# Order w, v, k, r, g with more slots, and strips of PE's rows for the mixes' deltas and the decays' projection

**Profile.** The page is one execution under the profiler, slowest core; times in us unless marked ns, Lnnn a source line. Parts: engine busy times, 40 slices in busy tenths (PEclk is TensorE's granted clock), DMA queues, the critical chain, the costliest instruction groups (busy, mean ns, idle before and its releaser), DMA issues. The chain is left out here.

```text
span 441.2 us, 4289 instructions; the slowest of 8 cores (420.1 to 441.2 us)
## 1 busy us (share of the span) xinstructions
PE 346.0 (78%) x1222; PEld 170.2 (39%) x1222; DVE 330.7 (75%) x383; ACT 149.4 (34%) x252; POOL 234.5 (53%) x207
## 2 busy tenths in 40 slices
PE   0675998457996854999878996999977578977992
PEld 0232443113332311334333653565523356655460
DVE  2768428989998999984789959842929969686911
ACT  1141045232153334212444263213366226224730
POOL 1000645455899947793667429661636738544620
PEclk9958899576998877688888687888996979999998
DMA  7502053778566635641338347346466759998002
GB/s 183 145 0 94 24 165 93 188 172 226 143 148 182 159 90 157 156 114 50 105 81 244 90 95 244 93 85 246 133 196 141 193 127 261 282 269 262 8 0 79
DMA packets 32843, 63.12 MB, mean 143 GB/s; under 512 B 4144, under 2 KB 27696, under 8 KB 32816
## 3 DMA queue, kind: packets, MB, share of 16 engines
q1 hardware_dynamic: 21568, 35.46, 31.1%
q10 hardware_dynamic: 11248, 27.34, 21.4%
HBM read 58.67 MB, written 4.12 MB: 142 GB/s over the span
## 5 line engine op out<-in xcount | busy, mean ns | idle before, releaser
L994 POOL TENSOR_TENSOR rs<-r_s,state 128x500 f32<-128x500 f32 x128 | 156.3, 1233 | 84.8 <-DVE state L820 77.5
L820 DVE TENSOR_TENSOR_SCAN state<-w_ps,kv 128x500 f32<-128x500 f32 x120 | 140.2, 1184 | 0.0
L1037 POOL TENSOR_TENSOR mixed<-mixed,xn 128x500 f32<-128x500 f32 x40 | 45.3, 1156 | 82.3 <-DVE mixed L910 82.3
L805 DVE TENSOR_TENSOR kv<-vrep,k_ps 128x1000 f32<-128x1000 f32 x64 | 75.0, 1172 | 10.6 <-DMA vrep<-v_rows 5.2
L672 PE MATMUL y_ps<-rs,value_sum 128*32 128x500 f32 x256 | 39.7, 697 | 16.9 <-POOL rs L994 9.1
L497 PE MATMUL front<-ahead_buf,mean_w 128*128 128x500 f32 x32 | 26.1, 964 | 22.2 <-DVE ahead_buf L931 13.8
L505 PE MATMUL front<-m_buf,tm_w 128*128 128x500 f32 x80 | 42.6, 671 | 0.0
L571 PE MATMUL front<-x_got,weights 128*128 128x104 f32 x256 | 34.3, 294 | 6.9 <-DMA weights<-in_W 5.2
L571 PEld LDWEIGHTS front<-x_got,weights 128*128 128x128 f32 x256 | 33.3, 209 | 15.7 <-issue 9.9
L910 DVE SCALAR_TENSOR_TENSOR mixed<-front,params,sx 128x500 f32<-128x500 f32 x40 | 28.1, 730 | 14.2 <-PE front L505 13.7
L497 PE MATMUL front<-ahead_buf,tm_w 128*128 128x500 f32 x32 | 21.9, 851 | 16.1 <-DVE ahead_buf L954 15.6
(11 more groups left out here) (126 smaller groups left out, 460.2 us busy)
## 6 DMA issues: line engine op xcount, KB each, us to landing
vrep<-v_rows SPq DMA_DIRECT2D x128, 250.0 KB, 4.0
weights<-in_W ACTq DMA_DIRECT2D x32, 512.0 KB, 7.9
ahead_buf<-in_x ACTq DMA_DIRECT2D x3, 1000.0 KB, 7.2
v_rows<-v_f ACTq DMA_DIRECT2D x8, 250.0 KB, 3.4
ahead_buf<-lists ACTq DMA_DIRECT2D x6, 298.0 KB, 8.2
out<-h_res ACTq DMA_DIRECT2D x3, 500.0 KB, 4.0
ahead_buf<-in_x SPq DMA_DIRECT2D x1, 1000.0 KB, 9.3
xn<-lists ACTq DMA_DIRECT2D x1, 298.0 KB, 19.3
```

The costliest lines, as they stand in the source:

```text
L805: nc.vector.tensor_tensor(kv[:, count // PAIR % KV_RING, :, 0:cols(g)], vrep[:, at:at + PAIR, 0:cols(g)], keys, ALU.mult).then_inc(kv_read ...
L820: nc.vector.tensor_tensor_scan(state[:, u % RING, 1:cols(g) + 1], w, kv[:, (g * UNITS + u) // PAIR % KV_RING, u % PAIR, 0:cols(g)], 0.0, A ...
L994: nc.gpsimd.tensor_tensor(rs[:, (g * UNITS + u) % RS_RING, 0:cols(g)], r, state[:, u % RING, 0:cols(g)], ALU.mult) \
L1037: last = nc.gpsimd.tensor_tensor(by_seq(x_f(f)[:, c, 0:cols(g)]), by_seq(x_f(f)[:, c, 0:cols(g)]), xn[:, c, 0:SIZES[g], 1:T + 1], ALU.add)
```

**Timings so far.**

| what | us |
|---|---|
| median of the timed runs | 452.47 |
| the profiled execution: its own time, span of its slowest core | 443.04, 441.2 |
| spans of the other cores | 420.1 to 439.4 |
| busy in the span: PE, VectorE, ScalarE, GpSimd | 346.0, 330.7, 149.4, 234.5 |
| start of the first copy of decays in each walk: 1, 2, 3, 4 | 70.45, 145.35, 232.34, 339.08 |
| last scans of a state end | 412.6 |
| longest piece of the chain that ended last: weights, at 388.92 | 16.33 |

**Computes.**

```python
h = tok(x)                                   # gated mean of two neighbouring tokens, w_tok 256x256
# attention (RWKV6), C = 256, 16 heads of 16, 5 mixes, A = 32, D = 64, on _layernorm(h)
sx = shift(x) - x;  xxx = x + sx * time_maa_x
m = tanh(xxx @ tm_w1).reshape(B, T, 5, A)
delta = einsum('btfa,fac->btfc', m, tm_w2)   # contracts over 32
xw, xk, xv, xr, xg = [x + sx * (time_maa_wkvrg + delta)[:, :, i] for i in range(5)]
r, k, v, g = xr @ Wr, xk @ Wk, xv @ Wv, silu(xg @ Wg)
w = exp(-exp(time_decay + tanh(xw @ td_w1) @ td_w2))   # the last one contracts over 64
state = w * state + k v^T;  y = r . (state + u k v^T)  # scan over T = 125
h = h + (groupnorm(y) * ln_w + ln_b) * g @ Wo
# eight experts (256 -> 1024 -> 256, gelu) on gathered rows of _layernorm(h), weighted and scattered
h = h + ffn(_layernorm(h))
```

**Patch.** The front's order becomes w, v, k, r, g, its slots move, and VectorE's sums of outputs, r and u terms stand two, three and two slots behind their matmuls instead of one. The deltas of each mix contract over a strip of 32 rows, on the rows where m for that mix stands (m and its weights are laid out anew, some twice), and the two halves of the decays' projection over 64 rows each, with td_h made twice; before, both went over 128 rows, padded with zeros. In the first group VectorE makes the three first sums with xn itself, and it makes the norm and gate of the last tail. The memsets of padding go; that of o_rows moves to GpSimd. The placing of rows moves from slots 12 to 14 of walk 0 to slots 19 to 26. The third expert moves from slot 19 of walk 3 to 28, the fourth from slot 4 of walk 4 to 5.

```diff
 AHEAD_SLOT = {"tok0": 0, "tok1": 1, "mean": 4, "var": 7}
 AHEAD_STEP = {"gate": 3, "cent": 5, "xn": 9, "sx": 10, "xxx": 11}
 DIFF_STEP = 26
-FRONT_SLOT = {"m": 12, "m4": 13, "td": 20, "ww0": 23, "ww1": 23, "v0": 18, "v1": 19, "k0": 21, "k1": 22, "r0": 24, "r1": 25,
-              **{f"delta{f}{c}": (17, 16, 15, 20, 23)[f] for f in range(NMIX) for c in range(NC)}}
-ADD_TURN = {2: 1, 1: 2, 3: 3, 4: 4}
-MIX_PART = {2: 0, 1: 1, 0: 2, 3: 0, 4: 1}
-MIX_AFTER = {3: "v1", 4: "k1"}
+FRONT_SLOT = {"m": 12, "m4": 18, "td": 17, "ww0": 19, "ww1": 19, "v0": 18, "v1": 19, "k0": 21, "k1": 22, "r0": 24, "r1": 25,
+              **{f"delta{c}{f}": (14, 16, 14, 20, 20)[f] for f in range(NMIX) for c in range(NC)}}
+RK_LAG, NOW_LAG, OUT_ADD_LAG = 3, 2, 2
+PLACES_STEP = {"place": 19, "turn": 24, "take": 26}
+MIX_PART = {0: 0, 2: 1, 1: 2, 3: 0, 4: 1}
+MIX_AFTER = {3: "td", 4: "v1"}
 LOAD_STEP = 10
 GATE_SLOT = {"g0": 1, "g1": 2}
 RUK_SLOT = {"ruk0": 3, "ruk1": 8}
-TABLE_SLOTS = {**{(n, u): name for n in range(NG) for u, name in ((7, "exp"), (12, "tanh"), (22, "exp"), (31, "tanh"))},
-               (NG - 1, 4): "gelu", (NG - 1, 8): "exp", (NG - 1, 12): "gelu", (NG - 1, 28): "gelu",
-               (NG, 4): "gelu", (NG, 9): "exp", (NG, 11): "gelu", (NG, 27): "exp", (NG, 29): "gelu", (NG + 1, 8): "exp"}
+TABLE_SLOTS = {**{(n, u): name for n in range(NG) for u, name in ((7, "exp"), (12, "tanh"), (20, "exp"), (31, "tanh"))},
+               (NG - 1, 4): "gelu", (NG - 1, 8): "exp", (NG - 1, 12): "gelu", (NG - 1, 29): "gelu", (NG - 1, 31): "gelu",
+               (NG, 4): "gelu", (NG, 9): "exp", (NG, 11): "gelu", (NG, 28): "exp", (NG, 29): "gelu", (NG + 1, 8): "exp"}
 SCAN_SLOT = {"var0": 27}
 TAIL_SLOT = {"var1": 9, "out0": 18, "out1": 20}
 TAKE_0, TAKE_1 = 23, 7
+NORM_STEP, AFFINE_STEP, GATE_STEP = (2, 12), (3, 13), (5, 15)
 YLAG = 5
 FRONT_BANKS, TAIL_BANKS = 4, 1
...
 NORM_SLOT = {"mean": 22, "var": 25, "turn0": 28, "turn1": 29, "turn2": 30}
-EXPERT_AT = [(n * UNITS + u) for n, u in ((NG - 1, 4), (NG - 1, 13), (NG - 1, 19), (NG, 4), (NG, 11), (NG, 16), (NG, 21), (NG, 26))]
+EXPERT_AT = [(n * UNITS + u) for n, u in ((NG - 1, 4), (NG - 1, 13), (NG - 1, 28), (NG, 5), (NG, 11), (NG, 16), (NG, 21), (NG, 26))]
 PICK_LAG, GATHER_LAG, HALF_LAG, OUT_LAG = -4, -2, 2, 4
 LISTS_SLOT, SPREAD_SLOT = (3, 6, 8, 10, 13, 15, 18, 20), 0
 LOAD_AT = {(1, 3): 0, (1, 13): 1, (1, 23): 2, (3, 1): 3}
...
     return u % BATCH * (K // BATCH) + u % K // BATCH
-def lora_rows(f):
-
-    first = f * LORA if f < NMIX - 1 else (f - 1) * LORA
-    return slice(first, first + LORA)
+def lora_rows(f, c):
+
+    slab, strip = {0: (0, 0), 2: (0, 1), 1: (0, 2 + c), 3: (1, 2 * c), 4: (1, 2 * c + 1)}[f]
+    return slab, slice(strip * LORA, (strip + 1) * LORA)
+
+
+LORA_STRIPS = (0, 2, 1, 1, 3, 4, 3, 4)
 def wait(eng, sem, value):
...
                     if g == 0 and use == "m":
                         pe.wait_ge(small_ready, 16 * SMALL)
                     wait(pe, xxx_ready, (g + 1) * NC)
-                    first = 0 if use == "m" else LORA
+                    first = 0 if use == "m" else P
                     dense(use, g, lambda i: tm_w1[:, i, first:first + P], lambda i: sq_xxx[:, i, :])
                 elif use.startswith("delta"):
-                    f = int(use[-2])
-                    was_read(pe, "m" if f < NMIX - 1 else "m4", g)
-                    single(use, g, tm_w2[:, f, out], m_a if f < NMIX - 1 else m_b)
+                    chunk, f = int(use[-2]), int(use[-1])
+                    out = slice(chunk * P, (chunk + 1) * P)
+                    slab, rows = lora_rows(f, chunk)
+                    was_read(pe, ("m", "m4")[slab], g)
+                    single(use, g, tm_w2[rows, slab, out], (m_a, m_b)[slab][rows])
                 elif use == "td":
-                    wait(pe, xw_ready, g + 1)
+                    wait(pe, xf_added[0], g + 1)
                     dense(use, g, lambda i: td_w1[:, i, :], lambda i: x_f(0)[:, i, :])
                 elif use in ("ww0", "ww1"):
                     was_read(pe, "td", g)
-                    single(use, g, td_w2[:, out], td_h)
+                    rows = slice(chunk * DW, (chunk + 1) * DW)
+                    single(use, g, td_w2[rows, out], td_h[rows])
                 else:
                     f, weight = {"k": (1, w_k), "v": (2, w_v), "r": (3, w_r), "g": (4, w_g)}[use[0]]
-                    wait(pe, xf_ready, g * (NMIX - 1) + ADD_TURN[f])
+                    wait(pe, xf_added[f], g + 1)
                     if g == 0:
                         pe.wait_ge(big_ready, 16 * 4)
                         if use[0] == "v":
...
             engine.tensor_tensor(diff[:, :, 0:cols(g)], x_in[:, 0:NC, 0:cols(g)], x_in[:, NC:2 * NC, 0:cols(g)],
                                  ALU.subtract).then_inc(diff_ready, 1)
+
+        def add_xn(engine, f, g):
+
+            for c in range(NC):
+                was_read(engine, f"delta{c}{f}", g)
+                last = engine.tensor_tensor(by_seq(x_f(f)[:, c, 0:cols(g)]), by_seq(x_f(f)[:, c, 0:cols(g)]),
+                                            xn[:, c, 0:SIZES[g], 1:T + 1], ALU.add)
+            last.then_inc(xf_added[f], 1)
+
+        def normalise(engine, c, g):
+
+            wait(engine, yrstd_ready, g * NC + c + 1)
+            engine.tensor_tensor(y[:, c, 0:cols(g)], y[:, c, 0:cols(g)], y_sq[:, c, 0:cols(g)],
+                                 ALU.mult).then_inc(yn_ready, 1)
+
+        def apply_gate(engine, c, g):
+
+            wait(engine, affine_ready, g * NC + c + 1)
+            was_read(engine, f"g{c}", g)
+            engine.tensor_tensor(y[:, c, 0:cols(g)], y[:, c, 0:cols(g)],
+                                 gate[:, g % 2, c, 0:cols(g)], ALU.mult).then_inc(z_ready, 1)
+
+        def finish_y(engine, u, g):
+
+            for c in range(NC):
+                if u == NORM_STEP[c]:
+                    normalise(engine, c, g)
+                if u == GATE_STEP[c]:
+                    apply_gate(engine, c, g)
         def make_sx(engine, g):
...
                     g = tail
                     if u == TAKE_1:
                         take_y(1, g)
+                    if tail == NG - 1:
+                        finish_y(nc.vector, u, tail)
                     for c in range(NC):
                         use = f"out{c}"
-                        if u == TAIL_SLOT[use] + 1:
+                        if u == TAIL_SLOT[use] + OUT_ADD_LAG:
                             filled(dve, use, g)
                             wait(dve, res_ready, g + 1)
                             first = moe_cols(g)
...
                 if front is not None:
                     g = front
                     for f in range(NMIX):
-                        if u == FRONT_SLOT[f"delta{f}0"] + 1:
+                        if u == FRONT_SLOT[f"delta0{f}"] + 1:
                             for c in range(NC):
-                                use = f"delta{f}{c}"
+                                use = f"delta{c}{f}"
                                 maa = params[:, COL["maa"] + f * NC + c:COL["maa"] + f * NC + c + 1]
                                 filled(dve, use, g)
                                 if f in MIX_AFTER:
...
                                 nc.vector.scalar_tensor_tensor(x_f(f)[:, c, 0:cols(g)], bank_of(use, g)[:, 0:cols(g)],
                                                                maa, sx[:, c, 0:cols(g)], ALU.add, ALU.mult) \
                                     .then_inc(read_sem(use, g), 1)
+                            if g == 0 and f < 3:
+                                add_xn(nc.vector, f, g)
+                    if g == 0 and u == PLACES_STEP["place"]:
+                        place_rows()
                     for c in range(NC):
-                        if u == FRONT_SLOT[f"r{c}"] + 1:
+                        if u == FRONT_SLOT[f"r{c}"] + RK_LAG:
                             use = f"r{c}"
                             wait(dve, r_copied, g * NC + c + 1)
...
                                         state[:, u % RING, 0:cols(g)], ALU.mult) \
                     .then_inc(rs_ready, 1)
-            def normalise(c, g):
-                wait(pool, yrstd_ready, g * NC + c + 1)
-                nc.gpsimd.tensor_tensor(y[:, c, 0:cols(g)], y[:, c, 0:cols(g)], y_sq[:, c, 0:cols(g)],
-                                        ALU.mult).then_inc(yn_ready, 1)
-
-            def apply_gate(c, g):
-                wait(pool, affine_ready, g * NC + c + 1)
-                was_read(pool, f"g{c}", g)
-                nc.gpsimd.tensor_tensor(y[:, c, 0:cols(g)], y[:, c, 0:cols(g)],
-                                        gate[:, g % 2, c, 0:cols(g)], ALU.mult).then_inc(z_ready, 1)
-
             def slot(n, u, ahead, front, scan, tail):
                 if scan is not None and u >= 2:
                     read_state(u - 2, scan)
                 if u < 2 and tail is not None:
                     read_state(UNITS - 2 + u, tail)
```

(62 more changed lines are left out.)

**Predicted.** Bound by a serial TensorE chain up to the first scan, later by VectorE except where it waits for TensorE. Gains 9 + 13 + 4 less 4 make 22 us of 452.5: 430 us, 8 in 10 between 420 and 443.

**After the run.** The kernel now needs 4.8% less time.

The changed kernel takes 427.44 us (median of 10 runs, 420.25 to 440.83) beside 452.75 us for the kernel before (10 runs, 443.11 to 454.56). The ratio is 0.952, with a 95% interval of 0.940 to 0.965. Its ten runs fall into two groups, five from 420.3 to 424.0 and five from 430.9 to 440.8 us, with the median between them, so a distance of a few us from 427.4 says little.

The account below looks back on a forecast made before the run.

Parts of the forecast that it names:

- the largest term: Walk 3: half of VectorE's 28.1 us of waits for outputs, r and the u term removed, 13 us.
- Half of the waits go, 13 us: Walk 3: later sum slots, some 6 us less TensorE per front and the moved expert remove half of 28.1 us.
- 4 us were charged for the later expert: Last walk and end: it takes over most of the moved expert, whose weights load later; 4 us lost.
- The route to a slower kernel that the prediction named: Late expert delays weight loads, last walk and end outgrow the front's gain, row strips run serially: about 458 us; slower 0.07.
- the prologue, 9 us: Before the first scan: 6 us less of deltas and 4.6 less waiting, about 2 taken back by w first.
- 4.6 us for the wait behind the places: Prologue: moving the places away removes the first deltas' wait behind them, 4.6 us gained.
- 6 for deltas on strips: Prologue: strips of rows running abreast make the deltas 6 us shorter; twelve of their matmul records had taken 7.62 us.
- 2 back for putting w first: Prologue: w's chain of two tanh and exp steps has less to hide behind; about 2 us lost.
- ten deltas in four turns, 42.6 us to 17: All groups of deltas on TensorE: if row strips run abreast, ten deltas become four turns, 42.6 us about 17.
- The forecast gave walk 1 nothing: First walk: hardly a wait of VectorE there, so no gain.
- The 4 us forecast for walk 2: Second walk: 4 of 10.7 us of VectorE's waits, of the same kinds as in walk 3, go.

Follow-up runs that it names:

- second profile of the changed kernel: The changed kernel, unaltered, run and profiled again on the second chip: 434.2 us, 0.948 of the kernel before; mean span of the cores 415.9 us.

**Why the prediction was right, and which of its steps missed.**

The forecast was 430 us with a range of 420 to 443; the measured time is 427.4. The direction, the size of the total and the place of the largest term were right. The steps on the prologue, the strips and the first two walks missed. That the total came out near is in part luck: in the profiles the cores' spans shrink by 10.9 us in the mean (18.0 in the second profile of the changed kernel), and in which stretch the rest of the 25 us lies is not known.

**Main cause.** VectorE sets the pace and runs its program in order, and before the change it stood waiting for TensorE: for the outputs, r and the u term 28.1 us in walk 3 on the slowest core. The largest single part of the gain is that VectorE now asks for those results later. With the three sums put back to one slot behind their matmuls, and nothing else undone, the changed kernel took 442.6 us beside 453.7 for the kernel before, a ratio of 0.976 against 0.948 to 0.952 with them, 11 to 13 us of the 25; with the later sums alone the kernel before became 9 us faster (458.2 to 448.9). Moving the third expert from slot 19 of walk 3 to slot 28 (and the fourth by one slot) gave 7 us alone (453.7 to 447.0); both together gave 15.5 (458.2 to 442.8), and everything else in the change 8.6 (442.8 to 434.2).

**Right: walk 3.** "Half of the waits go, 13 us" was forecast; walk 3 fell from 100.4 to 88.0 us in the mean of the cores. On the slowest core more than half of the 28.1 us went, all but 5.7, while those for deltas and copied keys grew from 2.4 to 8.6. It takes two things at once: the expert's move is worth 5.8 us of this walk without the later lags and 13.1 with them, and the lags alone give nothing there (103.7 us, at a low clock), as the mixes then wait (10.7 us on one core, 1.2 before).

**Right in sign: the last walk pays.** 4 us were charged for the later expert; walk 4 went from 71.4 to 73.8 us, and with the expert back in its old slot to 70.6. The chain that ended last in the changed kernel holds one wait of 18.30 us for weights and one of 14.11 us for repeated rows of v:

```profile
330.29 14.11 DMA vrep<-v_rows
...
367.41 18.30 DMA weights<-in_W
```

It had one of 16.33 us for weights before. The route to a slower kernel that the prediction named, a last walk held up by later weights, is there. It costs 2 to 3 us in the mean of the cores; on the two slowest cores walk 4 grew from 73.5 and 70.8 us to 80.1 and 79.4.

**Wrong: the prologue, 9 us.** It gave 0.7 us in the mean (71.8 to 71.1 us until the first scan). The forecast was 4.6 us for the wait behind the places, 6 for deltas on strips, and 2 back for putting w first. The step that failed is the 6 us for strips. With every delta over all 128 rows again, in the same order and slots, the first scan started at 67.1 us in the one execution profiled, so what is not the strips gave 4.7 us, and the strips took 4.0 of it back.

The parts, in means of the cores: the deltas start 5.9 us earlier (43.8 to 37.9; 37.5 with all rows). With all rows the way from there to the first copy of decays is 29.7 us instead of 28.0, so the new order and what else moved cost 1.7, near the 2 charged. With strips it is 33.2.

In the deltas themselves the strips save at most 2 us of the first group (7.4 to 8.6 us for its ten matmuls against 9.3), and part of that goes into waits for banks. The matmuls behind them then run in part at TensorE's lower clock: the four records with td_w take 3.70 us instead of 1.84 and the eight with w_k 5.32 instead of 3.52 on the slowest core, at a granted clock of 0.70 from 44 to 52 us where it is 1.00 with all rows. The 6 us rested on a wrong base too: the twelve records that took 7.62 us before ran at a granted clock of 0.73 (44 to 52 us), after TensorE had stood idle 4.56 us for the places. At 1.00, over all rows, twelve such records take 5.54 us (4.46 and 1.08). With strips they take 5.10 (3.10 and 2.00).

**Wrong: ten deltas in four turns, 42.6 us to 17.** They take 28.9 us. A pair abreast does take the time of one matmul (1.01 us for each of two pairs, against 1.07 for one strip by itself), but four banks serve the whole front, and a turn of two or four breaks up where a bank isn't free: the ten matmuls of one walk at a clock near full took 6.58 us in five pieces. The Trainium skill, "TensorEngine Tiling (Array Packing)", under "Gotcha 1: PSUM Pressure", says that row tiles write to different banks and that this raises the pressure on them. The traces agree: on the slowest cores TensorE stood idle 7.2 us ahead of deltas for readers of the banks (VectorE's mixes 3.3, ScalarE's copies of v 3.9), and 2.6 us (1.1 and 1.5) where the deltas went over all rows in the same slots. In the time of the kernel the strips weigh little: with all 128 rows again it took 433.4 us (423.3 to 437.6) beside 453.7, a ratio of 0.955. That is at most 6 us more for 19 us more of TensorE, and the runs overlap with those of the changed kernel (420.3 to 440.8). Walk 3 was 3 to 4 us longer without strips, and the prologue 4.0 shorter. How much of the remaining 8.6 us is theirs, how much the order's and the tail's, was not separated.

**Not foreseen: a gain in walk 1, and its return.** The forecast gave walk 1 nothing, as the slowest core showed 3 us of waits there. In the mean of the cores VectorE waited 4.4 us for r and 0.9 for the u term (71 to 147 us). With the later sums alone walk 1 fell from 75.7 to 71.8 us in the mean of the cores. The new front took most of that back (74.6, and 74.9 with all rows, so it is not the strips): over the first two walks (72 to 228 us) the mixes waited at most 0.3 us for deltas on any core before, and 7.5 us in the mean after. The 4 us forecast for walk 2 are not to be seen either (85.1 to 84.9 us).

**What to carry to other kernels.**

Where an engine that sets the pace reads the results of another in a fixed order, move its reads later before making the other engine faster: three constants were worth 9 to 13 us here, and 19 us less of TensorE's work at most 6. Then look where the wait went; in walk 3, with an expert's matmuls in it, the later reads alone gave nothing (100.4 to 103.7 us, at a lower clock), moving the expert alone 5.8, and both 9.9. A serial prologue is not shortened by the sum of what is taken out of one queue: follow each buffer to its reader's queue, and read the granted clock beside every duration that a forecast subtracts. 7.62 us for twelve records was a figure of a lower clock.

**What the runs showed of the hardware that was not expected.**

Strips of 32 rows run abreast like strips of columns (three matmuls of 500 columns in 1.32 us, one in 1.07), but only as far as free banks allow.

Less work on TensorE was followed by slower work. In the first front, with deltas over strips, the four fp32 records behind them took 3.24 to 3.70 us on all 32 cores of four profiled executions. With the same deltas over all rows they took 1.84 on all 8 cores of one, and the granted clock stayed at 1.00 from 36 to 66 us. From the start of those deltas to the first scan the changed kernel took 33.2 us with strips and 29.7 with all rows.

The granted clock of the same walk differs between cores of one execution, and its length with it: in the second profile of the changed kernel walk 2 took 78.6 us on three cores with 0.88 and 86.1 and 86.7 us on two with 0.72. With such spreads a part that is worth 1% can't be placed by one profile of it.
